# Order of the weighing runs and of the opening in a vision layer with attention and routed experts

### What is the reference?

```python
# x: 8 images (3, 512, 512); 16 x 16 patches, so 1024 tokens of 256 features for each image
h = patches(x) @ Wp + bp + (relu(xy @ W1 + b1) @ W2 + b2)
y = layernorm(h)                               # first norm
normed = layernorm(y) * gamma + beta           # second norm, of the first one's result
q, k, v = heads(normed @ W_qkv.T)              # 8 heads of 32
gate = sigmoid(heads(y @ W_gate.T + b_gate))
attn = softmax(q @ k.T * 32 ** -0.5)           # over j, for each row i
out = einsum('bhij,bhid->bhjd', attn, v) * gate
h = h + y + out @ W_final.T + b_final
H = gelu(layernorm(h) @ W1 + b1)               # 1024 wide
p = softmax(H @ Wg + bg); e = argmax(p)        # one of 8 experts for each token
h = h + p[e] * (H @ Wd[e] + bd[e])
```

### What does the change do?

The weighing runs move from the end of a step to the place right behind the score, and each is done one step later than before. Image 0 no longer has its position embedding first and a two-buffer stream of tiles: its eight tiles are loaded at once, four are embedded before the second position layer and four between its pairs; the position bias is added by VectorE; constants that only later stages need are loaded and split later. For all images the second norm's root is worked out from the first norm's variance (the mean of a normalised row is 0, and its variance v / (v + eps)), so that the second statistics go, and n is made straight from h, ahead of a. The stacking of a group is done by 12 DMAs in place of 24, with twice the bytes each, and the scores of a head wait for that head's three.

```diff
+        x_in = both("x_in")
+        stacked = [[S[f"stack{g}{hh}"] for hh in range(4)] for g in range(GROUPS)]
+        qk_parts = qk[:].rearrange("p w a t -> p (w a) t")
+        STACK = ((0, 3, 2), (1, 3, 1), (0, 4, 3))
         y_out = both("y_out")
...
         posr = nt
         posw2 = at[:, 0, 0:DC * D].rearrange("p (c d) -> p c d", c=DC)
-        posbias = at[0:2, 1, 0:D]
-        wf1_in = a[:].rearrange("p (c t) d -> p c (t d)", c=DC)
-        N_CONSTS = 20
+        posbias = at[:, 1, 0:2 * D].rearrange("p (a d) -> p a d", a=2)
+        x_first = pr[:, 2:7].rearrange("p a n -> p (a n)")[:, 0:(TILES - 2) * KC * P].rearrange(
+            "p (t k n) -> p t k n", t=TILES - 2, k=KC)
+        wf1_in = hres[:, 1].rearrange("p (c t) d -> p c (t d)", c=DC)
+        N_CONSTS, N_EARLY = 12, 7
 
...
-                        if k == min(4 * i + 5 + j // 2 * 2, (i // TILES + 1) * G_STEPS - 1)] for k in range(STEPS)}
+                        if k == min(4 * i + 6 + j // 2 * 2, (i // TILES + 1) * G_STEPS - 2 + j // 2)] for k in range(STEPS)}
         assert max(EMBED_AT) < G_STEPS and max(LOW0_AT) < STEPS
...
-            for dst, src in ((posin, pos_in), (posw1, pos_w1), (posw2, pos_w2), (posbias, pos_bias)):
-                sp.dma_start(dst, src).then_inc(S["pos_in"], 16)
-            for dst, src in ((wp[:], w_patch), (ident[:], identity), (vecs[:, 0, :], ln_gamma),
-                             (vecs[:, 1, :], ln_beta), (vecs[:, 2, :], b_gate), (wqk[:], w_qk), (wv[:], w_v),
-                             (wg[:], w_gate), (wfin[:], w_final), (bfin[:], b_final), (wf1_in, w_ffn1),
-                             (bf1[:], b_ffn1), (wr[:], w_router), (pick[:], pick_in), (up[:], upper),
-                             (rnk[:], rank), (brt[:], b_router), (sst[:], slot_start), (tid[:], token_id),
-                             (col[:], column)):
+            for dst, src in ((posin, pos_in), (posw1, pos_w1)):
+                sp.dma_start(dst, src).then_inc(S["pos_in0"], 16)
+            for t in range(2):
+                sp.dma_start(xt[:, t], x[0, t]).then_inc(x_in[t], 16)
+            for t in range(2, TILES):
+                sp.dma_start(x_first[:, t - 2], x[0, t]).then_inc(S[f"x_first{t // 2 - 1}"], 16)
+            for dst, src in ((vecs[:, 0, :], ln_gamma), (vecs[:, 1, :], ln_beta), (vecs[:, 2, :], b_gate),
+                             (ident[:], identity), (wqk[:], w_qk), (wv[:], w_v), (wg[:], w_gate)):
+                sp.dma_start(dst, src).then_inc(S["early"], 16)
+            for dst, src in ((bfin[:], b_final), (wf1_in, w_ffn1), (wfin[:], w_final), (bf1[:], b_ffn1),
+                             (wr[:], w_router), (pick[:], pick_in), (up[:], upper), (rnk[:], rank), (brt[:], b_router),
+                             (sst[:], slot_start), (tid[:], token_id), (col[:], column)):
                 sp.dma_start(dst, src).then_inc(S["consts"], 16)
 
...
-                    for r in range(3):
-                        src = slice(32 * hh, 32 * hh + 32)
-                        dst = slice(32 * r, 32 * r + 32)
-                        sp.dma_start(stq[dst, hh, :].bitcast(F32), qk[src, 0, r % 2, :].bitcast(F32)
-                                     ).then_inc(stacked[g], 16)
-                        sp.dma_start(stk[dst, hh, :].bitcast(F32), qk[src, 1, r // 2, :].bitcast(F32)
-                                     ).then_inc(stacked[g], 16)
-
-            load_tile(0, 0)
-            load_tile(0, 1)
-            load_rest(0)
+                    src = slice(32 * hh, 32 * hh + 32)
+                    for r, (first, end, step) in enumerate(STACK):
+                        sp.dma_start(st[32 * r:32 * r + 32, :, hh, :].bitcast(F32),
+                                     qk_parts[src, first:end:step, :].bitcast(F32)).then_inc(stacked[g][hh], 16)
 
...
-            def root(ln, b):
-
-                hold(pool, f"var{ln}", b + 1)
-                nc.gpsimd.tensor_scalar(vare[:, ln - 1], mv[:, ln - 1, :, 1], EPS, None, ALU.add
-                                        ).then_inc(S[f"eps{ln}"], 1)
-                wait(pool, f"eps{ln}", b + 1)
-                nc.gpsimd.tensor_tensor(rstd[:, ln - 1], vare[:, ln - 1], half_neg[:], ALU.pow
-                                        ).then_inc(S[f"rstd{ln}"], 1)
+            def root_1(b):
+
+                hold(pool, "var1", b + 1)
+                nc.gpsimd.tensor_scalar(vare[:, 0], mv[:, 0, :, 1], EPS, None, ALU.add).then_inc(S["eps1"], 1)
+                nc.gpsimd.tensor_scalar(vare[:, 1], mv[:, 0, :, 1], 1.0 + EPS, EPS * EPS, ALU.mult, ALU.add
+                                        ).then_inc(S["eps1"], 1)
+                wait(pool, "eps1", 2 * b + 2)
+                nc.gpsimd.tensor_tensor(rstd[:, 0:2], vare[:, 0:2], half_neg[:], ALU.pow).then_inc(S["rstd1"], 1)
+
+            def root_3(b):
+                hold(pool, "var3", b + 1)
+                nc.gpsimd.tensor_scalar(vare[:, 2], mv[:, 2, :, 1], EPS, None, ALU.add).then_inc(S["eps3"], 1)
+                wait(pool, "eps3", b + 1)
+                nc.gpsimd.tensor_tensor(rstd[:, 2], vare[:, 2], half_neg[:, 0], ALU.pow).then_inc(S["rstd3"], 1)
 
             def front(b, par):
-                root(1, b)
-                root(2, b)
+                root_1(b)
 
                 h = hres[:, par]
-                hold(pool, "n_ready", b + 1)
+                hold(pool, "a_ready", b + 1)
                 nc.gpsimd.tensor_tensor(h, h, a[:], ALU.add).then_inc(S["h_sum"], 1)
...
                 hold(pool, "fin_h", b * 4 + 4)
                 nc.gpsimd.dma_start(rows_view[b, :, :, HID:ROW], hres[:, par]).then_inc(S["h_out"], 16)
 
+            pool.wait_ge(S["consts"], 16 * N_CONSTS)
             front(0, 0)
...
 
-            pe.wait_ge(S["pos_in"], 16 * 4)
+            def position(t):
+                o = ps[:, 4 + t // 2, (t % 2) * D:(t % 2 + 1) * D]
+                for c in range(DC):
+                    last = mm(o, posr[:, c, t * P:(t + 1) * P], posw2[:, c, :], start=(c == 0), stop=(c == DC - 1),
+                              skip_group_check=True)
+                last.then_inc(S["pos_mm2"], 1)
+
+            def first_embed(t):
+                if t < 2:
+                    wait(pe, x_in[t], 16)
+                elif t % 2 == 0:
+                    wait(pe, f"x_first{t // 2 - 1}", 32)
+                source = xt[:, t] if t < 2 else x_first[:, t - 2]
+                for k in range(KC):
+                    last = mm(ps[:, t // 2, (t % 2) * D:(t % 2 + 1) * D], source[:, k, :], wp[:, k, :],
+                              start=(k == 0), stop=(k == KC - 1), skip_group_check=True)
+                last.then_inc(S["emb_mm"], 1)
+
+            pe.wait_ge(S["pos_in0"], 16 * 2)
             for c in range(DC):
                 for hf in range(2):
-                    mm(ps[:, 2 * c + hf, :], posw1[:, c * P:(c + 1) * P], posin[:, hf * HALF:(hf + 1) * HALF],
+                    mm(ps[:, 4 + 2 * c + hf, :], posw1[:, c * P:(c + 1) * P], posin[:, hf * HALF:(hf + 1) * HALF],
                        start=True, stop=True).then_inc(S["pos_mm"], 1)
+            pe.wait_ge(S["wp_in"], 16)
+            for t in range(4):
+                first_embed(t)
+            pe.wait_ge(S["pos_in1"], 16 * 2)
             pe.wait_ge(S["pos_relu"], 4)
-            pe.wait_ge(S["setup"], 1)
-            for t in range(TILES):
-                o = ps[:, 4 + t // 2, (t % 2) * D:(t % 2 + 1) * D]
-                for c in range(DC):
-                    mm(o, posr[:, c, t * P:(t + 1) * P], posw2[:, c, :], start=(c == 0), stop=False, skip_group_check=True)
-                mm(o, ones[0:2, :].bitcast(F32), posbias, start=False, stop=True, skip_group_check=True).then_inc(S["pos_mm2"], 1)
-            pe.wait_ge(S["pos_done"], 4)
+            for t in range(4):
+                position(2 * t)
+                position(2 * t + 1)
+                first_embed(t + 4)
 
             def embed(b, t, part):
 
                 if part == 0:
-                    wait(pe, x_in[t % 2], b * 64 + 16 * (t // 2 + 1))
+                    wait(pe, x_in[t % 2], b * 64 - 32 + 16 * (t // 2))
                     if t >= 2:
                         wait(pe, "emb_h", b * TILES + t - 1)
...
             def score(b, k):
                 g, i, hh = k // G_STEPS, (k % G_STEPS) // 4, k % 4
-                if k % G_STEPS == 0:
-                    wait(pe, stacked[g], (b * 24 + 24) * 16)
+                if k % G_STEPS < 4:
+                    wait(pe, stacked[g][hh], (b + 1) * 3 * 16)
                 if k >= SR:
                     wait(pe, "exp_done", b * STEPS + k - SR + 1)
...
             def front_start(b):
-                for t in range(TILES):
-                    for part in range(3):
-                        embed(b, t, part)
-                wait(pe, "emb_h", b * TILES + TILES)
+                wait(pe, "pos_done", 4)
                 for j in range(8):
                     turn(b, j)
                 wait(pe, "tr_read", b * 8 + 8)
@@ -600,8 +624,9 @@
```

(133 more changed lines are left out.)

### What did one profiled run look like?

The page is one execution under the profiler, slowest core; times in us unless marked ns, Lnnn a source line. Parts: engine busy times, 40 slices in busy tenths (PEclk is TensorE's granted clock), DMA queues, the critical chain, the costliest instruction groups (busy, mean ns, idle before and its releaser), DMA issues.

```text
span 1889.2 us, 29246 instructions
## 1 busy us (share of the span) xinstructions
PE 1668.8 (88%) x10884; PEld 1128.4 (60%) x10884; DVE 1222.3 (65%) x2027; ACT 946.8 (50%) x1564; POOL 311.1 (16%) x239
## 2 busy tenths in 40 slices
PE   8587799989999999999899999999797715999998
PEld 4445456646655564566466555645353504999998
DVE  0347767776776887677767768776766487444443
ACT  1144656575665657565746656475655330222222
POOL 0200200200020011002000200200000072455553
PEclk9789899999999999999999999999898957999999
DMA  3133041704342252417044432513060391566663
GB/s 117 34 92 95 15 106 51 156 1 116 96 101 62 79 129 46 107 51 156 4 121 100 91 83 65 129 38 90 11 146 1 85 205 62 181 202 206 205 198 133
DMA packets 124151, 187.31 MB, mean 99 GB/s; under 512 B 14941, under 2 KB 89325, under 8 KB 123888
## 3 DMA queue, kind: packets, MB, share of 16 engines
q1 hardware_dynamic: 108016, 121.48, 27.5%
q0 software_dynamic: 16000, 63.98, 10.4%
HBM read 84.72 MB, written 51.38 MB: 72 GB/s over the span
## 4 chain that ended last, share of the span: by engine, by line
PE 66%; DVE 19%; issue 7%; ACT 4%; DMA 1%; POOL 1%; SPq 1%; POOLq 0%; DVEq 0%; ACTq 0%
PE ps L481 12%; PE ps L722 11%; PE ps L495 10%; PE ps L448 8%; DVE nmax L1020 6%; PE ps L469 3%; PE ps L710 3%; DVE bst L873 3%; ACT pr L819 3%; PE ps L531 3%; PE ps L509 3%; PE ps L552 2%; PE ps L554 2%; PE ps L553 2%; PE ps L515 2%
## 5 line engine op out<-in xcount | busy, mean ns | idle before, releaser
L1020 DVE TENSOR_REDUCE nmax<-ps 128x1 f32<-128x1024 f32 x512 | 624.0, 1221 | 228.4 <-PE ps L481 219.5
L819 ACT ACTIVATE pr<-ps,nmax 128x1024 f32<-128x1024 f32 x512 | 570.1, 1114 | 302.5 <-DVE nmax L1020 297.6
L481 PE MATMUL ps<-stk,stq 96*128 96x512 f32 x1024 | 411.5, 486 | 78.2 <-ACT pr L819 57.9
L481 PEld LDWEIGHTS ps<-stk,stq 96*128 96x128 f32 x1024 | 171.6, 195 | 278.8 <-ACT pr L819 167.1
L495 PE MATMUL ps<-pr,vs 128*32 128x256 f32 x4096 | 275.1, 390 | 16.2 <-DVE vs L922 16.2
L722 PE MATMUL ps<-wd,hg 128*128 x1728 | 225.4, 287 | 0.0
L343 POOL TENSOR_SCALAR vare<-mv 128x8 f32<-128x8 f32 x24 | 5.7, 238 | 1311.2 <-DVE mv L877 1311.2
L722 PEld LDWEIGHTS ps<-wd,hg 128*128 128x128 f32 x1728 | 212.7, 193 | 0.0
L495 PEld LDWEIGHTS ps<-pr,vs 128*32 128x32 f32 x4096 | 109.8, 110 | 165.5 <-issue 78.5
L853 ACT ACTIVATE hg<-ps 128x512 fp32r<-128x512 f32 x144 | 78.5, 597 | 240.6 <-PE ps L710 240.6
L448 PE MATMUL ps<-wp,xt 128*128 128x256 f32 x768 | 196.1, 382 | 2.2 <-DMA xt<-x_in 1.5
(11 more groups left out here) (122 smaller groups left out, 1811.0 us busy)
## 6 DMA issues: line engine op xcount, KB each, us to landing
xt<-x_in SPq DMA_DIRECT2D x64, 384.0 KB, 3.1
stq<-qk SPq DMA_DIRECT2D x192, 128.0 KB, 2.5
stk<-qk SPq DMA_DIRECT2D x192, 128.0 KB, 2.5
token_rows<-staged_b SPq DMA_DIRECT2D x64, 256.0 KB, 4.2
token_rows<-staged_a SPq DMA_DIRECT2D x64, 256.0 KB, 4.5
token_rows<-hres POOLq DMA_DIRECT2D x8, 1024.0 KB, 5.2
wd_raw<-w_down SPq DMA_DIRECT2D x64, 128.0 KB, 3.3
rows<-token_rows,slot_from POOLq DMA_INDIRECT x72, 4.7
```

The costliest lines, as they stand in the source:

```text
L481: last = mm(ps[:, 2 * (k % SR) + j, :], stq[:, hh, i * P:(i + 1) * P], stk[:, hh, j * 512:(j + 1) * 512], start=True, stop=True)
L819: actv(pr[:, k % PR, :], ps[:, 2 * (k % SR):2 * (k % SR) + 2, :].rearrange("p a n -> p (a n)"), ACT.Exp, bias=nmax[:, k % 16:k % 16 + 1], ...
L1020: V.reduce_max(nmax[:, k % 16:k % 16 + 1], ps[:, 2 * (k % SR):2 * (k % SR) + 2, :].rearrange("p a n -> p (a n)"), AX_X, negate=True).then_ ...
```

### How long did it take before?

| what | value |
|---|---|
| time, median of 3 runs | 1888.89 us (1886.69 to 1890.84) |
| the profiled execution, its span | 1891.02 us, 1889.2 us |
| TensorE busy | 1668.8 us (88%) |
| VectorE, ScalarE, GpSimd busy | 1222.3, 946.8, 311.1 us |
| share of the chain of waits: TensorE, VectorE, issue, ScalarE | 66%, 19%, 7%, 4% |
| mean of one maximum (VectorE), of one exponential (ScalarE) | 1221 ns, 1114 ns |
| one score (two matmuls), TensorE, in the chain | 0.67 to 0.75 us |

### What did the forecast say?

The opening was taken to bound the time until the first scores, TensorE the attention steps' first half, and score, maximum and exponential the loop half. Savings 9 + 10 + 5 + 5 + 8 = 37 us gave 1852 us, range 1835 to 1868.

### What happened to the run time?

The edit saved 3.0% of the run time.

The changed kernel takes 1832.29 us, median of 4 runs (1825.64 to 1834.77), against 1889.07 us before (median of 4): 56.8 us less. The ratio of the runs is put at 0.9695, with a 95% interval from 0.9667 to 0.9722. The profiled executions have spans of 1830.8 and 1889.2 us, 58.4 us apart.

A forecast was written before the change was run, and what follows sets the result against it.

The forecast's parts named there:

- Embedding ends 9 us earlier: Image 0's opening: four tiles embedded before the positions, all eight preloaded, bias on VectorE; embedding ends near 50 to 55 us, 9 us off.
- One round of statistics and root less: Opening, where TensorE idles 17 us for two rounds: one round's statistics and root and the second normalise go, 10 us off.
- Stacking by head: Wait for stacked copies, given as 12.4 us: bytes stay and later heads arrive at the DMA's pace, so 5 us off.
- Image 0's middle: Middle of image 0: it loses the same statistics round as the opening, 5 us off.
- Later middles: Middles of later images: the statistics round is hidden under the hidden layer's matmuls, so no gain was counted.
- Weighing: Attention steps: runs one step later recover part of 16.2 us of waits for scaled values, 8 us off.
- The way to the other side: Attention steps: 112 exponentials each slip 0.7 us waiting for the weighing run, 78 us lost, ending at 1938 us; slower 0.06.

### Why the time came out below the range

The span is cut here at VectorE's row maxima: the opening ends at the first of them, an image's two groups run from the first to the last of 32 each, its middle lies between its two groups, and the end follows the last maximum of all.

The main cause of the 56.8 us is in image 0's opening, 35.8 us shorter to the first maximum, and the largest piece of that is the eight bias matmuls of two rows that no longer stand between the position matmuls. With them put back (and the positions ahead of the embedding) the kernel took 1852.81 us, with that order and no two-row matmuls 1832.87 us: 19.9 us, one run each, and 19.1 us between the openings of their profiles. Eight matmuls of 128 rows in the same places cost 3.5 us of opening, so 15.6 of the 19.1 us come from the two rows. By an estimate from the durations, some 4.8 us of these are breaks between matmuls of two and of 128 rows, and the other 10.8 us are TensorE's clock, which stayed at 1.2 GHz until behind the position matmuls. With two-row matmuls a pair of position matmuls took 2.0 us from first to last, without them 0.86 us once the clock had risen.

Point by point, with what was forecast first:

- **Embedding ends 9 us earlier: 20.5 us.** This is the step that failed. The forecast priced the second position layer's 16 matmuls at 16 us, "at the old pace", as if 1.00 us were what such a matmul costs. It is what it cost at 1.2 GHz with breaks beside two-row matmuls; at 2.4 GHz it is 0.43 us, and the layer took 6.9 us. That is 9.1 of the 11.5 us; the rest is the embedding itself, 22.9 us, near the low end of the 22 to 35 us allowed for it. Loading all tiles at once, which looked like part of the gain, brought little: with positions first, two-row matmuls and the rest of the new opening the last embedding ends at 61.9 us, against 62.84 us before, and the embedding takes 23.3 us in place of 24.7 us. Four tiles embedded ahead of the positions brought 0.6 us, no more than runs with the same opening differ.
- **One round of statistics and root less, 10 of 17 us: 8.0 us** (17.1 to 9.1 us between the last embedding and the first turn). Right in kind and nearly in size. The root that is left takes 2.95 us where each of the two took 1.68 us, as it works out both.
- **Stacking by head, 5 us: 5.1 us.** From the end of the projection to the first maximum it is 7.8 us less, and image 0's first group is 2.7 us longer, since later heads still come at the DMA's pace, as was argued. The wait that the forecast cited for it was misread, though: its 12.4 us are those of image 0's middle, and the wait in the opening was 7.1 us. That the size came out is in part luck.
- **Image 0's middle, 5 us: 4.1 us.** Right.
- **Later middles, nothing, as the statistics were to be hidden under the hidden layer: 6.8 us, and 11.4 us in the kernel with the weighing runs alone put back to their old step and place.** Missed. In the kernel before, TensorE waited 0.9 to 1.0 us for VectorE's copy of the router's sums in each of the middles of images 1 to 6, where the second statistics stood ahead of that copy; image 7, which has no next image's statistics in its middle, had no such wait. After, none of the six is left. With the weighing put back, the middles of images 1, 3 and 5 are 1.1 us shorter, those of 2, 4 and 6 2.7 us. The latter three were 1.5 us longer than the others before (35.0 against 33.5 us), and each had 3.4 us at the lower clock, which are gone: some 4.6 us in all. Why the clock fell there is not shown, as images 1, 3 and 5 had the same wait and kept the full clock in their middles. The waits could be read before; they were passed over because TensorE looked busy there on the whole.
- **Weighing, 8 us: 4.1 us net**, by the medians of the changed kernel and of the one with the weighing runs alone put back (1832.29 and 1836.43 us), which is near what runs of one kernel differ by. The mechanism was the one forecast, waits for scaled values that fell from 16.2 to 3.2 us, and the second groups gained 13 us by it, more than was counted. But 4.7 us come back in the middles, 2.4 us in the first groups and 2.5 us in the end; why was not examined.
- **The way to the other side, exponentials held up by the run behind their score**, was a real mechanism that the place in the step avoids: in the changed kernel such waits sum to 1.0 us, and with the runs one step later but at the end of the step, behind the embedding, to 50.0 us (1855.42 us). The opposite half, the right place in the old step, took 1866.03 us, as runs waited 36.3 us for scaled values. Neither half of the move is faster by itself.

So of the 20 us by which the forecast of 37 us fell short, 11.5 us are the embedding term and 6.8 us the later middles; the others nearly cancel. The terms of the statistics, the stacking and the middles are read from the two traces; no run took one of them alone. The end, 1.4 us shorter, and image 7's first group, 2.2 us shorter, were not examined.

The Trainium skill, "TensorE: Matmul & The Clock Gate", Part 1 under "What's actually happening", says of the clock gate that "the default state is throttled, and activity releases the throttle". The openings here agree: with a third matmul of 128 rows the first pair took 2.05 us where the later ones took 0.86 us. The same page of the Trainium skill advises, under "Why this matters for your kernels", to keep TensorE continuously busy so that it gets to the full clock; here the measurement decides otherwise: with the two-row matmuls TensorE was busy for 25.82 of 26.60 us and stayed at 1.2 GHz to the end of that stretch.

### What carries over to other kernels?

Before a matmul's duration is used as a price, compare it with the same shape elsewhere in the trace: a factor of about two was the clock here, and what stood between the matmuls was what held it there, so a small bias matmul can cost far more than its own time (2.4 us each here, 19.1 us for eight, against 0.43 us for one of 128 rows at the full clock). A wait of under 1 us that comes back once per image, on the engine that bounds the stage, is a term of the sum even where that engine looks full. When a run of matmuls needs an operand from one engine and frees a buffer for another, the step and the place in the step have to move together; here either alone lost more than both won.

### What did the runs show of the hardware that was not expected?

A matmul of two rows behind each two of 128 rows kept TensorE at 1.2 GHz for 25.3 us of nearly unbroken work (a pair took 2.0 us throughout, and the first record of the full clock came at 43.3 us, behind them, in the embedding); the same stream with 128 rows in that place had the full clock at 16.8 us, within the second tile. What of a two-row matmul matters to the clock, its rows or the breaks beside it, was not separated. One stretch speaks for the rows: the first position layer, matmuls of three rows that ran back to back for 7.19 us, did not bring the full clock either. In the changed kernel the embedding's 128-row matmuls follow it at once, at 12.48 us, and the first record of the full clock comes 4.0 us into them.

The breaks are a cost of their own: at each change between two and 128 rows the next weight load began only as the matmul before it ended, some 0.3 us a change (4.8 us in 16), while between matmuls of 128 rows it ran under the matmul. And the clock column of a window reads 1.00 where the trace has no clock record yet, so in an opening the durations have to be read instead.
